# Where a tile's projections stand, and how two heads' score products are interleaved, in a two-layer attention kernel

## The chip, the core and the metric

The kernel runs on one core of a Trainium2 chip. The time is device microseconds of one execution: 1648.38 us is the median of three runs before the change (1647.94 to 1650.31). Within a core, TensorE (PE) multiplies matrices into PSUM, VectorE (DVE), ScalarE (ACT) and GpSimd (POOL) work on what stands in PSUM and SBUF, and semaphores order them. Each engine takes its own instructions in order.

## The reference

Two transformer layers on 2 sequences of 1024 tokens with 128 features, each an attention and a feed-forward part. Cut to the attention, which fills most of the time:

```python
qkv = inputs @ W_qkv
scores = jnp.einsum('bhqd,bhkd->bhqk', q, k) / math.sqrt(HEAD_DIM)
scores = scores + bias[None]
scores = jnp.where(causal[None, None], scores, -jnp.inf)
attn = jax.nn.softmax(scores, axis=-1)
out = jnp.einsum('bhqk,bhkd->bhqd', attn, v)
return out.transpose(0, 2, 1, 3).reshape(B, S, Q_DIM) @ W_out
```

Layer 0 has 32 query heads on 16 key/value heads, 64 wide, and the bias (ALiBi); layer 1 has 16 query heads on 16 key/value heads and no bias. A gated feed-forward part stands between the two layers, and a mixture of experts at the end.

## The kernel before

The class `Attention` runs a layer as one pipeline. A **unit** is two heads of one sequence: 32 units in layer 0 and 16 in layer 1. A unit has eight query **tiles** of 128 rows (`QT = 8`). **Step** `s` works on tile `t = s % 8` of unit `u = s // 8`, and every engine walks the same list of steps, each with its own part. The order inside a step is written out by hand in `tensor`, `scalar`, `vector` and `gpsimd`; PE's is: transposes of the tile three steps back (`turn(e, 0)`, `LAG = 3`), `scores(s)`, the second group of transposes (`turn(e, 1)`, for tiles 4 to 7 alone), the output product `out(q)`, the projection `project(u, m)`, and the products with V (`values`).

- **Projection.** `project(u, m)` makes 512 columns of K (m = 0, 2) or Q (m = 1, 3) of a unit: three 512-column products into one PSUM bank. ACT copies the bank as the high part (`split_hi`), and DVE subtracts to get the low part (`a_Kl`, `a_Ql`). Before, one projection stands at the end of each of the tiles 0 to 3.
- **Scores.** A tile needs one chunk of up to 512 key columns in tiles 0 to 3 and two in tiles 4 to 7. Each chunk takes three products per head (Qh·Kh, Qh·Kl, Ql·Kh). Head 0 uses rows 0 to 63 of the array and head 1 rows 64 to 127; their products are issued alternately. `core.S[h]` holds 1024 columns (two banks) per head. Before, tiles 0 to 3 alternate between the two banks, so that their scores wait for the maximum of two tiles back (`freed = s - 2`).
- **Maximum, exponential, norm.** DVE's `most(s, h)` adds the bias, takes the maximum and frees the bank (`maxed`); ACT's `exp` follows; DVE's `recip(s - 2)` gives the reciprocals of the row sums, and POOL's `norm` multiplies both heads' rows by them (`normed`), which the transposes of the step after wait for.
- **The ring.** Transposes, output products and (before) projections share three PSUM banks, TP0, TP1 and PJ, in turn. A fill waits until the fill three before it has been moved out (`wait_emptied(r - 3)`), by ACT or by DVE.
- **Values and output.** `values` collects four tiles' results in bank O, ACT copies it (`o_copied`), and `out(q)` multiplies it by the output weights. Before, `out` stands at tile 0 and tile 1.

Of the kernel before, what the change touches and what calls it, by code (L numbers as in the profile page):

```python
# [202 lines left out]
class Attention:  # L203
# [3 lines left out]
    def __init__(self, core, ctx, name, nq, w_q, w_k, w_out, slopes):  # L207
        nc = core.nc
        self.core, self.nq, self.name = core, nq, name
        self.w_q, self.w_k, self.w_out, self.slopes = w_q, w_k, w_out, slopes  # L210
        self.alibi = slopes is not None
        self.pairs = nq * KVH // 2
        self.units = BATCH * self.pairs
        self.n = self.units * QT

        def sb(n, shape, dt=F32):
            return ctx.enter_context(nc.sbuf_tensor(f"{name}_{n}", shape, dt))

# [12 lines left out]
        self.raw_loaded = [sem(f"raw_loaded{k}") for k in range(2)]  # L231
        self.w_o_loaded = [sem(f"w_o_loaded{k}") for k in range(2)]
        self.scaled = sem("scaled")
        self.hi_ready = sem("hi_ready")
        self.w_ready = sem("w_ready")
        self.filled = sem("filled")
        self.act_moved = sem("act_moved")
        self.dve_moved = sem("dve_moved")
        self.scored = sem("scored")
        self.maxed = sem("maxed")  # L240
        self.exped = sem("exped")
        self.split_hi = sem("split_hi")
        self.valued = sem("valued")
        self.o_copied = sem("o_copied")
        self.recip_done = sem("recip_done")
        self.normed = sem("normed")
        self.count_ring()
# [18 lines left out]


    def projected(self, s):
        u, t = (s + 6) // QT, s % QT
        if t > 3 or not 0 <= u < self.units:  # L270
            return None
        return u, {2: 0, 3: 1, 0: 2, 1: 3}[t]

    def split_of(self, u, m):
        if m == 0:
# [14 lines left out]
        return q, (2 * part, 2 * part + 1) if q % 2 else (part, part + 1)  # L290

    def outed(self, s):
        for late in (10, 13):
            q = (s - LAG - late) // 4
            if 0 <= q < self.n // 4 and s == 4 * q + LAG + late and late == (10 if q % 2 else 13):
                return q
        return None

# [3 lines left out]
    def count_ring(self):  # L302


        self.fill, self.emptied = {}, []
        done = {"act": 0, "dve": 0}

        def add(key, engine, parts=1):
            self.fill[key] = len(self.emptied)
            done[engine] += parts  # L310
            self.emptied.append((engine, done[engine]))

        self.split = {}
        for m in range(2):
            self.split[0, m] = len(self.split)
            add(("project", 0, m), "dve")
        for s in self.steps():
            e = s - LAG
            for c in self.chunks(e):
                add(("turn", e, c, 0), "act")  # L320
                add(("turn", e, c, 1), "dve")
            if (q := self.outed(s)) is not None:
                add(("out", q), "dve")
            if pj := self.projected(s):
                self.split[pj] = len(self.split)
                add(("project", *pj), "dve")

    def bank(self, r):
        return self.core.ring[r % 3]
# [38 lines left out]
    def pool_weights(self, pool, p):  # L368


        nc, k = self.core.nc, p % 2
        pool.wait_ge(self.raw_loaded[k], 48 * (p // 2 + 1))
        if self.alibi:
            for h in range(2):
                cols = self.raw[k][:, 0, h * D:(h + 1) * D]
                nc.gpsimd.tensor_scalar(cols, cols, 1.0 / float(self.slopes[2 * p + h]), 0.0, ALU.mult, ALU.add)\
                    .then_inc(self.scaled, 1)
            pool.wait_ge(self.scaled, 2 * p + 2)
        if p >= 2:
            pool.wait_ge(self.filled, self.fill["project", 2 * (p - 2) + 1, 3] + 1)  # L380
# [28 lines left out]
    def tensor(self, pe):  # L409
        nc, core, n = self.core.nc, self.core, self.n  # L410

        def project(u, m):
            p, b, k = u // BATCH, u % BATCH, (u // BATCH) % 2
            part, half = 1 - m % 2, m // 2
            r = self.fill["project", u, m]
            tok = slice(b * SEQ + half * 512, b * SEQ + (half + 1) * 512)
            if m == 0:
                wait(pe, self.w_ready, p + 1)
            self.wait_emptied(pe, r - 3)
            out = self.bank(r)  # L420
            nc.tensor.matmul(out[:], self.w_hi[k][:, part, :], self.xh[:, tok], start=True, stop=False)
            nc.tensor.matmul(out[:], self.w_lo[k][:, part, :], self.xh[:, tok], start=False, stop=False)
            nc.tensor.matmul(out[:], self.w_hi[k][:, part, :], self.xl[:, tok], start=False, stop=True)\
                .then_inc(self.filled, 1)

        def scores(s):
            u, t = s // QT, s % QT
            if t % 4 == 0:
                for m in ((0, 1) if t == 0 else (2, 3)):
                    self.wait_emptied(pe, self.fill["project", u, m])  # L430
            for c in self.chunks(s):
                freed = s - 2 if t in (1, 2, 3) or (t == 4 and c == 0) else s - 1
                k0, k1 = c * 512, min((c + 1) * 512, (t + 1) * P)
                kh, kl = self.split_of(u, 2 * c)
                qh, ql = (q[:, t % 4 * P:(t % 4 + 1) * P] for q in self.split_of(u, 1 + 2 * (t // 4)))
                for i, (q, k) in enumerate(((qh, kh), (qh, kl), (ql, kh))):
                    for h in range(2):
                        if i == 0:
                            wait(pe, self.maxed, 2 * freed + h + 1)
                        rows = slice(h * D, (h + 1) * D)  # L440
                        col = (t % 2) * 512 if t < 4 else k0
                        mm = nc.tensor.matmul(core.S[h][:, col:col + k1 - k0], q[rows, :], k[rows, 0:k1 - k0],  # L442
                                              start=(i == 0), stop=(i == 2))
            mm.then_inc(self.scored, 1)

        def turn(e, c):

# [44 lines left out]
        for s in self.steps():  # L492
# [7 lines left out]
                turn(e, 1)  # L500
            if (q := self.outed(s)) is not None:
                out(q)
            if pj := self.projected(s):
                project(*pj)
            q, tiles = self.values_due(s)
            for k in tiles:
# [4 lines left out]
    def scalar(self, act):  # L511
        nc, core, n = self.core.nc, self.core, self.n

        def project(u, m):
            r = self.fill["project", u, m]
            wait(act, self.filled, r + 1)
            nc.scalar.activation(self.split_of(u, m)[0][:], self.bank(r)[:], ACT.Copy).then_inc(self.split_hi, 1)

        def exp(e, h):
            nk = (e % QT + 1) * P  # L520
# [19 lines left out]
        for s in self.steps():  # L540
# [2 lines left out]
                move(s - LAG, 0)  # L543
            if 0 <= s - 1 < n:
                exp(s - 1, 1)
            if 1 in turns:
                move(s - LAG, 1)
            if s < n:
                exp(s, 0)
            if pj := self.projected(s):  # L550
# [10 lines left out]
    def vector(self, dve):  # L561
        nc, core, n = self.core.nc, self.core, self.n

        def project(u, m):
            r = self.fill["project", u, m]
            hi, lo = self.split_of(u, m)
            wait(dve, self.split_hi, self.split[u, m] + 1)
            nc.vector.tensor_tensor(lo[:], self.bank(r)[:], hi[:].bitcast(F32), ALU.subtract)\  # L568
                .then_inc(self.dve_moved, 1)

        def most(s, h):
            t, p = s % QT, s // (BATCH * QT)
            nk = (t + 1) * P
            if h == 0:
                wait(dve, self.scored, s + 1)
# [5 lines left out]
            col = (t % 2) * 512 if t < 4 else 0  # L581
            nc.vector.tensor_tensor_reduce(  # L582
                out=self.prob[h][s % 4][:, 0:nk], in0=core.S[h][:, col:col + nk], in1=self.rel[:, SEQ - nk:SEQ],
                scale=-slope / 8, scalar=3e38, op0=ALU.add, op1=ALU.min,
                accum_out=self.neg_max[:, h, s % 4:s % 4 + 1]).then_inc(self.maxed, 1)

# [27 lines left out]
        for m in range(2):  # L614
            project(0, m)
        for s in self.steps():
            if s >= 1 and (pj := self.projected(s - 1)):
                project(*pj)
            if 0 <= s - 2 < n:
                recip(s - 2)  # L620
# [7 lines left out]
                move(s - LAG, 1)  # L628
            if (q := self.outed(s)) is not None:
                add(q)  # L630


def attention_layer(core, name, nq, w_q, w_k, w_v, w_out, slopes, x_in=None, bo=None):
# [527 lines left out]
```

## Time and profile before

| | before |
|---|---|
| median of three runs | 1648.38 us |
| the profiled execution | 1647.16 us, of which the span of its instructions is 1645.40 us |
| PE busy | 1483.0 us, 90% of the span |
| DVE, ACT, POOL busy | 69%, 67%, 37% |
| mean granted TensorE clock | 0.973 of full speed |

"Busy" is the time in which at least one instruction of an engine ran. A matmul's row lasts longer than the array is taken by it, so the start of the next matmul says more than the length of a row. The two attention loops fill about 50 to 1015 us and 1100 to 1600 us of the span, and the unit that the rows below show comes around every 29.92 us (tile 3's scores start at 501.32 us and again at 531.24 us).

### The profile page before, as it was taken

The numbers are of one execution on the slowest core, as the hardware profiler recorded it, in microseconds if no ns is written. First come the engines' busy times: TensorE is split into PE (matmuls) and PEld (weight loads), VectorE is DVE, ScalarE is ACT, GpSimd is POOL, SyncE is SP. The second block draws the span as 40 slices with busy tenths as digits, with TensorE's granted clock in tenths as the row PEclk, the third lists the DMA queues.
The fourth block names the chain that finished last, engine by engine and source line by source line (L and its number), as shares of the span: only waits on it lengthen the run. The fifth ranks groups of instructions, "written<-read, shape, count | busy, mean of one in ns | idle before, by whom it ended". The sixth has DMA issues, their size and how long they took to land. (4 is left out here: it accounts for less than half of the span.)

```text
span 1645.4 us, 38995 instructions
## 1 busy us (share of the span) xinstructions
PE 1483.0 (90%) x14462; PEld 957.6 (58%) x14462; DVE 1136.3 (69%) x3007; ACT 1095.3 (67%) x2610; POOL 616.0 (37%) x868
## 2 busy tenths in 40 slices
PE   5899999999999999999999997868999999999982
PEld 4556656566566565565665654555566665665652
DVE  5677777777777777777777775456777777777753
ACT  4667767777677677776776775246676776776752
POOL 2344444344444443444444432013434444434330
PEclk9999999999999999999999998988999999999995
DMA  1000000000000000000000000000000000000000
GB/s 48 5 2 6 7 2 6 7 1 7 6 2 6 7 2 6 6 7 2 6 6 2 3 2 16 12 11 5 1 6 7 2 6 6 2 7 3 1 2 27
DMA packets 19440, 10.99 MB, mean 7 GB/s; under 512 B 7849, under 2 KB 18994, under 8 KB 19250
## 3 DMA queue, kind: packets, MB, share of 16 engines
q1 hardware_dynamic: 19250, 8.47, 1.9%
q8 instruction: 118, 1.93, 0.5%
q14 instruction: 72, 0.59, 0.1%
HBM read 7.41 MB, written 1.05 MB: 5 GB/s over the span
## 5 line engine op out<-in xcount | busy, mean ns | idle before, releaser
L398 POOL TENSOR_SCALAR a_prob<-a_prob,a_recip 128x128 f32<-128x128 f32 (+7 forms) x768 | 566.3, 751 | 902.1 <-DVE a_recip L602 901.5
L525 ACT ACTIVATE a_prob<-a_prob,a_neg_max 128x128 f32<-128x128 f32 (+7 forms) x768 | 592.3, 771 | 203.8 <-DVE a_neg_max L582 203.8
L582 DVE CUSTOM_DVE_ANT_0 a_prob<-scores,a_rel 128x128 f32<-128x128 f32 (+7 forms) x768 | 549.3, 752 | 136.1 <-PE scores L442 136.1
L473 PE MATMUL O<-a_PT,a_V 128*64 128x512 f32 (+3 forms) x2304 | 435.5, 500 | 1.7 <-ACT a_PT L534 1.7
L458 PEld LDWEIGHTS TP<-ident,a_prob 64*128 64x128 f32 x4956 | 284.2, 138 | 207.7 <-issue 169.7
L458 PE MATMUL TP<-ident,a_prob 64*128 64x64 f32 x4956 | 365.2, 231 | 32.5 <-DVE a_Kl L568 19.5
L534 ACT ACTIVATE a_PT<-TP 128x512 f32<-128x512 f32 (+3 forms) x470 | 239.5, 510 | 102.2 <-PE TP L458 83.0
L442 PE MATMUL scores<-a_Kh,a_Qh 64*128 64x512 f32 (+3 forms) x1152 | 281.1, 393 | 28.0 <-DVE a_neg_max L582 24.9
L473 PEld LDWEIGHTS O<-a_PT,a_V 128*64 128x64 f32 x2304 | 141.6, 136 | 187.1 <-issue 157.3
L442 PE MATMUL scores<-a_Kl,a_Qh 64*128 64x512 f32 (+3 forms) x1152 | 241.3, 351 | 0.0
L442 PE MATMUL scores<-a_Kh,a_Ql 64*128 64x512 f32 (+3 forms) x1152 | 233.9, 345 | 0.0
L593 DVE COPY a_PT<-TP 128x512 f32<-128x512 f32 (+3 forms) x384 | 187.8, 489 | 55.2 <-PE TP L458 55.1
L458 PE MATMUL PJ<-ident,a_prob 64*128 64x64 f32 x1956 | 184.4, 229 | 1.7 <-POOL a_prob L398 1.1
L442 PEld LDWEIGHTS scores<-a_Kh,a_Qh 64*128 64x128 f32 x1152 | 146.1, 193 | 60.8 <-DVE a_neg_max L582 42.6
L458 PEld LDWEIGHTS PJ<-ident,a_prob 64*128 64x128 f32 x1956 | 148.9, 138 | 44.7 <-issue 39.2
L525 ACT ACTIVATION_READ_ACCUMULATOR a_prob<-a_prob,a_neg_max 128x1 f32 x768 | 146.7, 191 | 0.0
L593 DVE COPY a_PT<-PJ 128x512 f32<-128x512 f32 (+2 forms) x192 | 128.4, 669 | 23.9 <-PE PJ L458 20.0
L442 PEld LDWEIGHTS scores<-a_Kh,a_Ql 64*128 64x128 f32 x1152 | 137.5, 186 | 9.6
L442 PEld LDWEIGHTS scores<-a_Kl,a_Qh 64*128 64x128 f32 x1152 | 133.9, 187 | 7.6
L486 PE MATMUL PJ<-a_w_o,a_o_sb 128*128 128x128 f32 x736 | 105.1, 286 | 3.1
L486 PEld LDWEIGHTS PJ<-a_w_o,a_o_sb 128*128 128x128 f32 x736 | 89.1, 191 | 11.0 <-issue 7.9
L611 DVE TENSOR_TENSOR x<-PJ,x 128x512 f32<-128x512 f32 x92 | 63.6, 692 | 37.4 <-PE PJ L486 37.4
(147 smaller groups left out, 1288.8 us busy)
## 6 DMA issues: line engine op xcount, KB each, us to landing
x<-L_attn_inputs SPq DMA_DIRECT2D x4, 256.0 KB, 3.8
a_raw<-L_attn_W_qkv SPq DMA_DIRECT2D x16, 64.0 KB, 2.0
a_raw<-L_attn_W_qkv SPq DMA_DIRECT2D x32, 32.0 KB, 1.9
a_w_o<-L_attn_W_out SPq DMA_DIRECT2D x16, 64.0 KB, 1.9
out<-x SPq DMA_DIRECT2D x1, 1024.0 KB, 6.1
a_wv<-L_attn_W_qkv SPq DMA_DIRECT2D x1, 512.0 KB, 5.5
a_wv<-L_attn_Wv SPq DMA_DIRECT2D x1, 512.0 KB, 4.7
a_raw<-L_attn_Wq SPq DMA_DIRECT2D x8, 64.0 KB, 2.1
```

Of the source, the lines that this page charges most:

```text
L398: nc.gpsimd.tensor_scalar(p, p, self.recip[:, h, e % 4:e % 4 + 1], 0.0, ALU.mult, ALU.add)\
L442: mm = nc.tensor.matmul(core.S[h][:, col:col + k1 - k0], q[rows, :], k[rows, 0:k1 - k0], start=(i == 0), stop=(i == 2))
L458: mm = nc.tensor.transpose(self.bank(rs[half])[:, col:col + D], self.prob[h][e % 4][rows, k * P:(k + 1) * P], core.ident[rows, rows])
L473: mm = nc.tensor.matmul(core.O[h * D:(h + 1) * D, lo:512], self.V[:, b * QT + k, j * D:(j + 1) * D], self.PT[g][:, h, k, lo:512], start=(k ...
L486: mm = nc.tensor.matmul(self.bank(r)[:, k * C:(k + 1) * C], self.o_sb[q % 2][:, k * P:(k + 1) * P], self.w_o[p % 2][:], start=True, stop=True)
L525: nc.scalar.activation(p[:, 0:nk], p[:, 0:nk], ACT.Exp, bias=self.neg_max[:, h, e % 4:e % 4 + 1], scale=-1.0, accum_out=self.row_sum[:, h, ...
L534: nc.scalar.activation(self.PT[t // 4][:, :, 4 * c:4 * c + nk, q0:q0 + D], self.bank(r)[:, 0:2 * nk * D].rearrange("p (h k q) -> p h k q", ...
L582: nc.vector.tensor_tensor_reduce(out=self.prob[h][s % 4][:, 0:nk], in0=core.S[h][:, col:col + nk], in1=self.rel[:, SEQ - nk:SEQ], scale=-s ...
L593: nc.vector.tensor_copy(self.PT[t // 4][:, :, 4 * c:4 * c + nk, q0:q0 + D], self.bank(r)[:, 0:2 * nk * D].rearrange("p (h k q) -> p h k q" ...
L611: nc.vector.tensor_tensor(x, self.bank(r)[:].rearrange("p (n c) -> p n c", c=C), x, ALU.add)\
```

## The change

Three things change. The projections leave the ring: they go into the second bank of each head's scores, which tiles 0 to 3 now leave free (their scores always use the first bank, and so wait for the maximum of one tile back), and two of them stand together at tile 0 and two at tile 2. The output products move from tiles 0 and 1 to tiles 2 and 0 (six steps earlier for the first half of a unit's queries, one step for the second). In tiles 5 to 7 head 1's products start three behind head 0's, and each head signals its own scores. In the diff's last four pieces, ACT copies the first of two projections behind `exp(s, 0)` and the second a step later behind `exp(s - 1, 1)`, and DVE takes the first at the start of a step, ahead of `recip`, and the second at its end.

```diff
     def projected(self, s):
         u, t = (s + 6) // QT, s % QT
-        if t > 3 or not 0 <= u < self.units:
-            return None
-        return u, {2: 0, 3: 1, 0: 2, 1: 3}[t]
+        if t not in (0, 2) or not 0 <= u < self.units:
+            return ()
+        return ((u, 2), (u, 3)) if t == 0 else ((u, 0), (u, 1))
...
     def outed(self, s):
-        for late in (10, 13):
+        for late in (7, 9):
             q = (s - LAG - late) // 4
-            if 0 <= q < self.n // 4 and s == 4 * q + LAG + late and late == (10 if q % 2 else 13):
+            if 0 <= q < self.n // 4 and s == 4 * q + LAG + late and late == (9 if q % 2 else 7):
                 return q
...
-            self.wait_emptied(pe, r - 3)
-            out = self.bank(r)
+            if half == 0:
+                wait(pe, self.split_lo, self.split_count(u, m) - 2 + 1)
+            elif u > 0:
+                wait(pe, self.maxed, 2 * (QT * u - 1) + m % 2 + 1)
+            else:
+                wait(pe, self.split_lo, self.split_count(u, m) - 2 + 1)
+            out = core.S[m % 2][:, 512:1024]
...
             for c in self.chunks(s):
-                freed = s - 2 if t in (1, 2, 3) or (t == 4 and c == 0) else s - 1
                 k0, k1 = c * 512, min((c + 1) * 512, (t + 1) * P)
                 kh, kl = self.split_of(u, 2 * c)
                 qh, ql = (q[:, t % 4 * P:(t % 4 + 1) * P] for q in self.split_of(u, 1 + 2 * (t // 4)))
-                for i, (q, k) in enumerate(((qh, kh), (qh, kl), (ql, kh))):
-                    for h in range(2):
-                        if i == 0:
-                            wait(pe, self.maxed, 2 * freed + h + 1)
-                        rows = slice(h * D, (h + 1) * D)
-                        col = (t % 2) * 512 if t < 4 else k0
-                        mm = nc.tensor.matmul(core.S[h][:, col:col + k1 - k0], q[rows, :], k[rows, 0:k1 - k0],
-                                              start=(i == 0), stop=(i == 2))
-            mm.then_inc(self.scored, 1)
+                products += [(c, i, q, k, k0, k1) for i, (q, k) in enumerate(((qh, kh), (qh, kl), (ql, kh)))]
+            lead = 3 if t >= 5 else 0
+            for j in range(len(products) + lead):
+                for h in range(2):
+                    i = j - lead * h
+                    if not 0 <= i < len(products):
+                        continue
+                    c, part, q, k, k0, k1 = products[i]
+                    if part == 0:
+                        wait(pe, self.maxed, 2 * (s - 1) + h + 1)
+                        if t == 4 and c == 1 and h == 0 and u + 1 < self.units:
+                            wait(pe, self.split_lo, self.split_count(u + 1, 1) + 1)
+                    rows = slice(h * D, (h + 1) * D)
+                    mm = nc.tensor.matmul(core.S[h][:, k0:k1], q[rows, :], k[rows, 0:k1 - k0],
+                                          start=(part == 0), stop=(part == 2))
+                    if i == len(products) - 1:
+                        mm.then_inc(self.scored, 1)
...
+            for pj in self.projected(s - 1)[1:]:
+                project(*pj)
...
-            if pj := self.projected(s):
+            for pj in self.projected(s)[:1]:
                 project(*pj)
...
-            if s >= 1 and (pj := self.projected(s - 1)):
+            for pj in self.projected(s - 1)[:1]:
                 project(*pj)
...
+            for pj in self.projected(s - 1)[1:]:
+                project(*pj)
```

PE's order at tile 7's scores, before (`x2` is one product of each head, Kh01 and Kl01 are the first 512 keys, Kh1 and Kl1 the second):

```order
L442 MATMUL scores<-a0_Kh01,a0_Qh1 128x512 [waits a0_maxed] x2
L442 MATMUL scores<-a0_Kl01,a0_Qh1 128x512 x2
L442 MATMUL scores<-a0_Kh01,a0_Ql1 128x512 x2
L442 MATMUL scores<-a0_Kh1,a0_Qh1 128x512 [waits a0_maxed] x2
L442 MATMUL scores<-a0_Kl1,a0_Qh1 128x512 x2
L442 MATMUL scores<-a0_Kh1,a0_Ql1 128x512 x2
```

And now, at the same place:

```order
L452 MATMUL scores<-a0_Kh01,a0_Qh1 128x512 [waits a0_maxed]
L452 MATMUL scores<-a0_Kl01,a0_Qh1 128x512
L452 MATMUL scores<-a0_Kh01,a0_Ql1 128x512
L452 MATMUL scores<-a0_Kh1,a0_Qh1 128x512 [waits a0_maxed]
L452 MATMUL scores<-a0_Kh01,a0_Qh1 128x512 [waits a0_maxed]
L452 MATMUL scores<-a0_Kl1,a0_Qh1 128x512
L452 MATMUL scores<-a0_Kl01,a0_Qh1 128x512
L452 MATMUL scores<-a0_Kh1,a0_Ql1 128x512
L452 MATMUL scores<-a0_Kh01,a0_Ql1 128x512
L452 MATMUL scores<-a0_Kh1,a0_Qh1 128x512 [waits a0_maxed]
L452 MATMUL scores<-a0_Kl1,a0_Qh1 128x512
L452 MATMUL scores<-a0_Kh1,a0_Ql1 128x512
```

The first three products are head 0's alone, the next six alternate between the heads, and the last three are head 1's alone; before, all twelve stood in pairs.

PE's order behind the second group of transposes at tile 0, now (o_sb1 is the half unit that ended last; before, o_sb0 stood here, and one projection, into TP0):

```order
L497 MATMUL PJ<-a0_w_o0,a0_o_sb1 128x128 [waits a0_dve_moved,a0_o_copied]
L497 MATMUL PJ<-a0_w_o0,a0_o_sb1 128x128 x3
L425 MATMUL scores<-a0_xh,a0_w_hi1 128x512 [waits a0_maxed]
L426 MATMUL scores<-a0_xh,a0_w_lo1 128x512
L427 MATMUL scores<-a0_xl,a0_w_hi1 128x512
L425 MATMUL scores<-a0_xh,a0_w_hi1 128x512 [waits a0_maxed]
L426 MATMUL scores<-a0_xh,a0_w_lo1 128x512
L427 MATMUL scores<-a0_xl,a0_w_hi1 128x512
```

The second projection came here from tile 1, whose output product went to tile 2.

ACT's order from tile 0's exponential of head 0 (prob00) to the copy of O, now; before, the copy into Qh1 stood two rows further down, just ahead of the copy into o_sb0:

```order
L536 ACTIVATE a0_prob00,a0_row_sum<-a0_prob00,a0_neg_max 128x128 [waits a0_recip_done,a0_maxed]
L527 ACTIVATE a0_Kh1<-scores 128x512 [waits a0_projected]
L545 ACTIVATE a0_PT1<-TP0 128x2x4x64 [waits a0_filled]
L536 ACTIVATE a0_prob10,a0_row_sum<-a0_prob10,a0_neg_max 128x128 [waits a0_recip_done,a0_maxed]
L527 ACTIVATE a0_Qh1<-scores 128x512 [waits a0_projected]
L545 ACTIVATE a0_PT1<-PJ 128x2x3x64 [waits a0_filled]
L536 ACTIVATE a0_prob01,a0_row_sum<-a0_prob01,a0_neg_max 128x256 [waits a0_recip_done,a0_maxed]
L570 ACTIVATE a0_o_sb0<-O 128x512 [waits a0_filled,a0_valued]
```

The copy of the second projection's high part now stands ahead of the move of tile 6's second group (PJ).

## Rows read from the trace of the kernel before

**Rows 1.** Busy time by stretch: us, then each engine's busy us and instructions, clock

```profile
100.00:1000.00 900.00, 854.66 (x8802) 545.50 (x8799) 657.32 (x1747) 639.49 (x1504) 378.49 (x538) 1.00 0.02 5
```

**Rows 2.** PE's waits from 100 to 1000 us: total us, times, longest

```profile
PE scores L442 <- DVE a_neg_max L582: 14.4, 30, 0.5
PE TP L458 <- DVE a_Kl L568: 12.6, 30, 0.4
PE PJ L421 <- DVE a_Kl L568: 11.0, 29, 0.4
```

**Rows 3.** Timeline of PE, tile 3: start us, us, instruction, [idle before]

```profile
501.32 0.47 PE L442 MATMUL scores<-a_Kh,a_Qh 64*128 64x512 f32 x1
...
502.70 0.50 PE L421 MATMUL PJ<-a_xh,a_w_hi 128*128 128x512 f32 x1 [0.38 <-DVE a_Kl L568]
503.04 0.39 PE L422 MATMUL PJ<-a_xh,a_w_lo 128*128 128x512 f32 x1
503.27 0.40 PE L423 MATMUL PJ<-a_xl,a_w_hi 128*128 128x512 f32 x1
503.60 1.94 PE L473 MATMUL O<-a_PT,a_V 128*64 128x512 f32 x8
```

**Rows 4.** Timeline of PE, tile 3 of layer 1's last unit, without a projection

```profile
1569.37 0.47 PE L442 MATMUL scores<-a_Kh,a_Qh 64*128 64x512 f32 x1
...
1570.30 1.94 PE L473 MATMUL O<-a_PT,a_V 128*64 128x512 f32 x8
```

**Rows 5.** Timeline of PE, tile 5's first products

```profile
509.15 0.48 PE L442 MATMUL scores<-a_Kh,a_Qh 64*128 64x512 f32 x2
509.47 0.39 PE L442 MATMUL scores<-a_Kl,a_Qh 64*128 64x512 f32 x2
509.70 0.40 PE L442 MATMUL scores<-a_Kh,a_Ql 64*128 64x512 f32 x2
```

**Rows 6.** Timeline of PE, tile 7, from its scores to its values

```profile
515.27 0.48 PE L442 MATMUL scores<-a_Kh,a_Qh 64*128 64x512 f32 x1
516.23 0.50 PE L442 MATMUL scores<-a_Kh,a_Qh 64*128 64x512 f32 x1 [0.48 <-DVE a_neg_max L582]
...
517.49 0.39 PE L442 MATMUL scores<-a_Kh,a_Ql 64*128 64x512 f32 x1
...
517.93 1.72 PE L473 MATMUL O<-a_PT,a_V 128*64 128x512 f32 x8
```

**Rows 7.** Timeline of PE, tile 0's scores to tile 2's scores

```profile
520.11 0.57 PE L442 MATMUL scores<-a_Kh,a_Qh 64*128 64x128 f32 x2
...
521.37 1.16 PE L486 MATMUL PJ<-a_w_o,a_o_sb 128*128 128x128 f32 x8
522.38 0.50 PE L421 MATMUL TP<-a_xh,a_w_hi 128*128 128x512 f32 x1
...
523.80 0.36 PE L442 MATMUL scores<-a_Kh,a_Qh 64*128 64x256 f32 x1
...
525.51 1.13 PE L486 MATMUL PJ<-a_w_o,a_o_sb 128*128 128x128 f32 x8
...
527.27 0.87 PE L473 MATMUL O<-a_PT,a_V 128*64 128x256 f32 x8
528.07 0.27 PE L458 MATMUL TP<-ident,a_prob 64*128 64x64 f32 x1
...
528.59 0.42 PE L442 MATMUL scores<-a_Kh,a_Qh 64*128 64x384 f32 x2
```

**Rows 8.** Timeline of PE's weight loads, tile 0's second group of transposes

```profile
520.98 0.32 PEld L458 LDWEIGHTS TP<-ident,a_prob 64*128 64x128 f32 x7 [0.23 <-ACT a_PT L534]
```

**Rows 9.** Timelines of ACT, DVE and POOL from tile 0's projection to tile 7's norm

```profile
523.38 0.60 ACT L517 ACTIVATE a_Kh<-TP 128x512 fp32r<-128x512 f32 x1 [0.67 <-PE TP L423]
524.62 0.16 DVE L602 RECIPROCAL a_recip<-a_row_sum 128x2 f32<-128x2 f32 x1
524.87 2.22 POOL L398 TENSOR_SCALAR a_prob<-a_prob,a_recip 128x1024 f32<-128x1024 f32 x2 [2.20 <-DVE a_recip L602]
```

More of the change, by code:

```diff
@@ L241, in __init__ @@
         self.exped = sem("exped")
+        self.projects = sem("projected")
         self.split_hi = sem("split_hi")
+        self.split_lo = sem("split_lo")
         self.valued = sem("valued")
@@ L269, in projected, with split_count @@
         u, t = (s + 6) // QT, s % QT
-        if t > 3 or not 0 <= u < self.units:
-            return None
-        return u, {2: 0, 3: 1, 0: 2, 1: 3}[t]
+        if t not in (0, 2) or not 0 <= u < self.units:
+            return ()
+        return ((u, 2), (u, 3)) if t == 0 else ((u, 0), (u, 1))
+    def split_count(self, u, m):
+        return 4 * u + m
     def split_of(self, u, m):
@@ L311, in add @@
             self.emptied.append((engine, done[engine]))
[L313 to L316, printed above, removed]
         for s in self.steps():
@@ L379, in pool_weights @@
         if p >= 2:
-            pool.wait_ge(self.filled, self.fill["project", 2 * (p - 2) + 1, 3] + 1)
+            pool.wait_ge(self.projects, self.split_count(2 * (p - 2) + 1, 3) + 1)
         nc.gpsimd.tensor_copy(self.w_hi[k][:], self.raw[k][:]).then_inc(self.hi_ready, 1)
@@ L414, in project @@
             part, half = 1 - m % 2, m // 2
-            r = self.fill["project", u, m]
             tok = slice(b * SEQ + half * 512, b * SEQ + (half + 1) * 512)
@@ L418, in project @@
                 wait(pe, self.w_ready, p + 1)
-            self.wait_emptied(pe, r - 3)
-            out = self.bank(r)
[L421 to L424, printed above, removed]
+            if half == 0:
[5 more added lines that the diff above has]
+            out = core.S[m % 2][:, 512:1024]
+            nc.tensor.matmul(out, self.w_hi[k][:, part, :], self.xh[:, tok], start=True, stop=False)
+            nc.tensor.matmul(out, self.w_lo[k][:, part, :], self.xh[:, tok], start=False, stop=False)
+            nc.tensor.matmul(out, self.w_hi[k][:, part, :], self.xl[:, tok], start=False, stop=True)\
+                .then_inc(self.projects, 1)
         def scores(s):
@@ L428, in scores @@
             if t % 4 == 0:
-                for m in ((0, 1) if t == 0 else (2, 3)):
-                    self.wait_emptied(pe, self.fill["project", u, m])
+                wait(pe, self.split_lo, self.split_count(u, 1 if t == 0 else 3) + 1)
+            products = []
             for c in self.chunks(s):
-                freed = s - 2 if t in (1, 2, 3) or (t == 4 and c == 0) else s - 1
                 k0, k1 = c * 512, min((c + 1) * 512, (t + 1) * P)
@@ L502, in tensor @@
                 out(q)
-            if pj := self.projected(s):
+            for pj in self.projected(s):
                 project(*pj)
@@ L514, in project @@
         def project(u, m):
-            r = self.fill["project", u, m]
-            wait(act, self.filled, r + 1)
-            nc.scalar.activation(self.split_of(u, m)[0][:], self.bank(r)[:], ACT.Copy).then_inc(self.split_hi, 1)
+            wait(act, self.projects, self.split_count(u, m) + 1)
+            nc.scalar.activation(self.split_of(u, m)[0][:], core.S[m % 2][:, 512:1024], ACT.Copy)\
+                .then_inc(self.split_hi, 1)
         def exp(e, h):
@@ L549, in scalar @@
                 exp(s, 0)
-            if pj := self.projected(s):
+            for pj in self.projected(s)[:1]:
                 project(*pj)
@@ L564, in project @@
         def project(u, m):
-            r = self.fill["project", u, m]
             hi, lo = self.split_of(u, m)
-            wait(dve, self.split_hi, self.split[u, m] + 1)
-            nc.vector.tensor_tensor(lo[:], self.bank(r)[:], hi[:].bitcast(F32), ALU.subtract)\
-                .then_inc(self.dve_moved, 1)
+            wait(dve, self.split_hi, self.split_count(u, m) + 1)
+            nc.vector.tensor_tensor(lo[:], core.S[m % 2][:, 512:1024], hi[:].bitcast(F32), ALU.subtract)\
+                .then_inc(self.split_lo, 1)
         def most(s, h):
@@ L573, in most @@
             nk = (t + 1) * P
-            if h == 0:
-                wait(dve, self.scored, s + 1)
+            wait(dve, self.scored, 2 * s + h + 1)
             if s >= 4:
@@ L580, in most @@
             slope = float(self.slopes[2 * p + h]) if self.alibi else 1.0
-            col = (t % 2) * 512 if t < 4 else 0
             nc.vector.tensor_tensor_reduce(
-                out=self.prob[h][s % 4][:, 0:nk], in0=core.S[h][:, col:col + nk], in1=self.rel[:, SEQ - nk:SEQ],
+                out=self.prob[h][s % 4][:, 0:nk], in0=core.S[h][:, 0:nk], in1=self.rel[:, SEQ - nk:SEQ],
                 scale=-slope / 8, scalar=3e38, op0=ALU.add, op1=ALU.min,
```

2 lines of the change are left out of this document (removed).

## The prediction

> **What bounds the kernel now.** I read the busy times by stretch first. In the 900 us of layer 0's loop PE is busy for 854.66 us, at a granted clock of 1.00, which is the 2.4 GHz level; DVE has 657, ACT 639 and POOL 378 [rows 1]. So PE sets the pace, and a change counts by what it does to PE's own row of work and to PE's waits. The waits come second: three kinds matter, each once in a unit of 29.92 us, at 14.4, 12.6 and 11.0 us over 30 units [rows 2], together 1.27 us a unit. One is for a maximum (tile 7's scores), two are for a projection's low part, which still holds a bank of the ring (tile 1's transposes, tile 3's projection). Third, the timeline of PE, by the starts of its matmuls, since a matmul's row is longer than the time that it takes from the next one.
>
> **A lone head's products.** A pair of 512-column products, one of each head, starts 0.32 us and then 0.23 us after the pair before it [rows 5]: the two heads' halves of the array work side by side. One 512-column product on the whole array also takes 0.23 us to the next, from 503.04 to 503.27 [rows 3]. A product whose partner head is not there should therefore save nothing: it takes the slot of a pair. With head 1 three behind, tiles 5 to 7 need three slots more, 3 x 0.23 = 0.69 us each. In tiles 5 and 6 no wait for a maximum shows before, so there this is bare cost: +1.38 us a unit. I take half a slot as its lower end (0.115, if a lone product streamed as fast as the two of a pair do on average); this is the second rival below.
>
> **Tile 7.** Before, head 0's first product starts at 515.27, head 1's must wait until 516.23, and the values start at 517.93: 2.66 us [rows 6]. Now head 1's first product stands fourth, 0.32 + 0.23 + 0.23 = 0.78 us after head 0's, and tile 7 itself starts 0.69 us later behind tile 6; so it is wanted 1.47 us after the old start of the tile, and the maximum was there after 0.96 us. That wait goes, with 0.5 us to spare. Head 1's six products end their slots as before: the last starts at 0.78 + 5 x 0.23 = 1.93, and from the last product to the values it is 0.44 us (517.49 to 517.93): 2.37 us, so -0.29 us.
>
> **Tile 3.** Scores to values take 2.28 us with the projection and its wait [rows 3], and 0.93 us in the last unit, which has no projection [rows 4]: -1.35 us.
>
> **Tile 2.** It keeps one projection, and gets a second one and an output product. A projection that follows another should take three slots, 0.69 us (0.78 if its first has the 0.32 us gap). The output product took 1.01 us at tile 0 (521.37 to 522.38); at tile 1 it took 1.76 us with a projection (525.51 to 527.27) [rows 7], and a projection alone is 0.90 us (502.70 to 503.60) [rows 3], so it may be 0.86 us. I take 0.95: +1.64 us (1.55 to 1.79).
>
> **Tiles 0 and 1.** From tile 0's scores to tile 2's it is now 528.59 - 520.11 = 8.48 us [rows 7]. By PE's own work the new stretch goes so, counted from tile 0's scores: tile 1's scores at 3.69 + 0.69 (the second projection) = 4.38. Tile 1's second group of transposes needs a bank that ACT empties after the first group. At tile 0 that wait ended 0.87 us after the scores' start (520.98) [rows 8], and the other seven transposes took until 521.37, 0.39 us; tile 1 has eleven left, 0.39 to 0.61 us, say 0.50. So 5.75 us. Values 0.80 us (527.27 to 528.07), and tile 7's sixteen transposes 0.52 us (528.07 to 528.59): tile 2's scores could start at 7.07.
>
> But tile 7's transposes need POOL's norm. Its chain starts at the first projection (522.38, 2.27 us after tile 0's scores, unchanged): ACT's copy at 523.38, DVE's low part, then the reciprocal at 524.62, which stands behind that low part on DVE, and POOL from 524.87 for 2.22 us [rows 7, 9]. In the same count POOL ends at 4.76 + 2.22 = 6.98; with 0.09 us for the signal (the reciprocal ended at 524.78, POOL began at 524.87) it is 7.07. Before, PE was held up by tile 1's output product and projection and came later than that. Now head 1's transposes of tile 7 are wanted at 6.55 + 0.26 = 6.81. So **a new wait of 0.26 us** appears on PE, for POOL, and tile 2's scores start at 7.07 + 0.26 = 7.33. The stretch gives 7.33 - 8.48 = -1.15 us (-1.41 without the wait). Behind POOL's norm nothing else waits, and behind the waiting PE stands the rest of tile 2.
>
> **What is hidden.** Tiles 1 to 4 now wait for the maximum of one tile back. The shortest distance is tile 1's scores to tile 2's, 7.33 - 4.38 = 2.95 us, with maxima over 256 columns; tile 7's wait came behind maxima over 896 columns. I cost it at nothing; one such wait as long as tile 7's would be 0.96 - 0.32 = 0.64 us. The second high part on ACT now stands ahead of the move of tile 6's second group and of O's copy: 0.60 us [rows 9] of work earlier in ACT's order. By the same count ACT is done with both moves just before PE asks, so nothing, with the third rival as the other end. The copies themselves are as many as before, and no DMA moves.
>
> **The sum.** Per unit: +1.38 (tiles 5 and 6) - 0.29 (tile 7) - 1.15 (tiles 0, 1) + 1.64 (tile 2) - 1.35 (tile 3) = **+0.23 us**. The two layers have 48 units; the first and last of each layer differ, so I count 46: +10.6 us. On the profiled execution (1647.16 us) that is 1657.8; it stands 1.2 us under the median of the runs, which I leave in the range. Forecast: 1658 us. In other words, nearly all that the projections' move gives back (-0.86 with the new wait, tiles 0 to 3) is spent on slots with one head in tiles 5 and 6.
>
> Low ends together (no wait for POOL, output product 0.86): 0.23 - 0.26 - 0.09 = -0.12 us a unit, 1642 us. High ends (second projection at tile 2 0.78, output 1.01): +0.38, 1665 us.
>
> **Rivals.**
>
> *The norm is there in time.* If POOL's chain ends 0.26 us earlier, or ACT and DVE get to the first projection sooner, PE does not wait at tile 2. Then a unit costs -0.03 us: 1646, no change, and with the other terms low 1642, just faster. It decides at 6.81 us after tile 0's scores. For it: ACT waited 0.67 us for that projection, so it is free early. Against it: the chain hangs on PE's own projection, which does not move, and each of its links has its row [rows 9].
>
> *Lone products overlap.* If a product without a partner takes 0.115 us, the nine more slots of a unit cost 1.04 instead of 2.07 us and a unit gains 0.80 us: 1610 us, clearly faster. Against it: 0.23 us for one product on the whole array [rows 3]. It would decide as soon as a lone slot is under 0.20 us (0.23 / 9 = 0.026 us less). The Trainium skill bears on this one: its page "TensorE: Matmul & The Clock Gate", section "Back-to-back issue gap", gives 131 ns for each 512-column matmul in a sustained stream, and about 216 ns for one alone; by the 131 ns, an estimate from that page, the nine slots would cost 1.18 us and the time would be about 1617 us. By that rule the trace disagrees: a stream of three such products here runs at 0.23 us, near the page's other figure.
>
> *ACT comes late.* If ACT, with the second high part ahead of the move of tile 6's second group, falls behind, tile 7's transposes wait for the bank, up to the 0.60 us of that copy less the 0.26 us that POOL's wait hides anyway: 0.34 us more a unit, 0.57 in all, 1647 + 46 x 0.57 = 1673 us. It decides if that move ends later than 6.81 us after tile 0's scores. For it: ACT already held a bank too long at tile 0 [rows 8]. Against it: ACT is busy 71% of the stretch [rows 1].
>
> **Chances.** What three runs of this kernel can tell from no change is about 0.2%, 3.3 us. My forecast 0.52 (slower). The norm in time 0.27, of which same 0.18 and faster 0.09. Lone products overlap 0.06 (faster). ACT late 0.12 (slower). Something else that gains 0.03 (faster). So faster 0.18, same 0.18, slower 0.64. The range that leaves out the overlap and the outer part of ACT's lateness is 1642 to 1672 us; the forecast's own is 1650 to 1666.
>
> **What would show it.** In the new profile: tiles 5 and 6 from the first product to the values 0.69 us longer, with three starts 0.23 us apart for one head at either end; no wait for a maximum at tile 7 and 2.37 us there; 0.93 us at tile 3; no waits of PE for a low part; and in their place a wait of tile 7's transposes for POOL of about 0.26 us in each unit, so that tile 2's scores start 7.33 us after tile 0's. The forecast is wrong if lone products are closer than 0.23 us, if the waits at tiles 1 to 4 for a maximum appear, or if tile 7's transposes wait for ACT instead of POOL, and for longer.

## The result, and the profile after

The changed kernel takes 1590.3 us (median of four runs, 1590.03 to 1592.92) against 1648.2 us before: a ratio of 0.9653, 95% interval 0.9639 to 0.9668, so 58 us faster. The forecast was 1658 us.

The page's first part, of the changed kernel:

```profile
span 1588.3 us, 39035 instructions
PE 1477.6 (93%) x14462; PEld 993.9 (63%) x14462; DVE 1145.0 (72%) x3007; ACT 1089.3 (69%) x2610; POOL 613.6 (39%) x868
```

PE did as many products as before (14462) in nearly as much busy time; what went is mostly time between them. The busy time in 100 to 960 us, layer 0's loop (answers to [rows 1]; the columns are PE, PEld, DVE, ACT and POOL, then the granted clock):

```profile
100.00:960.00 860.00, 844.17 (x8717) 563.80 (x8718) 657.49 (x1729) 629.48 (x1495) 372.83 (x534) 1.00 0.02 5
```

PE is now busy 844 of 860 us, 98%, where it was 855 of 900, 95%; the clock is the same 1.00. PE's waits in the same stretch (answers to [rows 2]):

```profile
PE TP L469 <- ACT a_PT L545: 9.5, 39, 0.3
PE PJ L469 <- ACT a_PT L545: 4.9, 20, 0.3
```

All three kinds of before are gone from the list. In their place PE waits twice a unit for ACT, which empties a bank of the ring ahead of the second group of transposes at tiles 0 and 1; 14.4 us in all, against 38.0.

The timeline of PE through one unit of the changed kernel (answers to [rows 3, 5, 6, 7]); L452 are score products, L484 values, L497 the output product, L425 the first product of a projection:

```profile
485.08 1.94 PE L484 MATMUL O<-a_PT,a_V 128*64 128x512 f32 x8
...
490.64 0.53 PE L452 MATMUL scores<-a_Kh,a_Qh 64*128 64x512 f32 x2
490.95 0.51 PE L452 MATMUL scores<-a_Kl,a_Qh 64*128 64x512 f32 x2
...
491.97 1.72 PE L484 MATMUL O<-a_PT,a_V 128*64 128x512 f32 x8
...
494.14 0.54 PE L452 MATMUL scores<-a_Kh,a_Qh 64*128 64x512 f32 x2
...
495.64 0.87 PE L484 MATMUL O<-a_PT,a_V 128*64 128x256 f32 x8
...
496.96 0.47 PE L452 MATMUL scores<-a_Kh,a_Qh 64*128 64x512 f32 x1
497.27 0.39 PE L452 MATMUL scores<-a_Kl,a_Qh 64*128 64x512 f32 x1
497.50 0.39 PE L452 MATMUL scores<-a_Kh,a_Ql 64*128 64x512 f32 x1
497.74 0.57 PE L452 MATMUL scores<-a_Kh,a_Qh 64*128 64x512 f32 x2
...
499.51 1.73 PE L484 MATMUL O<-a_PT,a_V 128*64 128x512 f32 x8
...
501.69 0.31 PE L452 MATMUL scores<-a_Kh,a_Qh 64*128 64x128 f32 x2
...
502.57 0.27 PE L469 MATMUL PJ<-ident,a_prob 64*128 64x64 f32 x1 [0.27 <-ACT a_PT L545]
...
508.88 0.42 PE L452 MATMUL scores<-a_Kh,a_Qh 64*128 64x384 f32 x2
...
513.00 0.48 PE L452 MATMUL scores<-a_Kh,a_Qh 64*128 64x512 f32 x2
...
513.88 1.51 PE L484 MATMUL O<-a_PT,a_V 128*64 128x512 f32 x6
```

A unit now comes around in 513.88 - 485.08 = 28.80 us against 29.92, 1.12 us less, and 48 units make 54 of the 58 us. Where they come from, term by term (the measured ones from starts in this fence and in the rows of before; tile 2's from the whole timeline of before, where it lasted 2.65 us, and tiles 5 and 6 of before 1.22 and 1.40 us):

| part of a unit | predicted, us | measured, us |
|---|---|---|
| tile 0's scores to tile 2's | -1.15 | 7.19 - 8.48 = -1.29 |
| tile 2's scores to tile 3's | +1.64 | 4.12 - 2.65 = +1.47 |
| tile 3, scores to values | -1.35 | 0.88 - 2.28 = -1.40 |
| tiles 5 and 6 | +1.38 | 1.33 - 1.22 and 1.50 - 1.40: +0.21 |
| tile 7 | -0.29 | 2.55 - 2.66 = -0.11 |
| sum | +0.23 | -1.12 |

One term fails. At tile 5 head 0's first product starts at 490.64, and the row that begins there holds two products of Kh and Qh. A window that holds the second of them alone (491.12 to 491.15) gives its start:

```profile
490.67 0.50 PE L452 MATMUL scores<-a_Kh,a_Qh 64*128 64x512 f32 x1
```

This is head 1's first product. The program has it behind three more of head 0's, and it started 0.03 us after head 0's first, ahead of head 0's second (490.95). The lone slots that were to cost 0.69 us are not there. The 0.11 us that tile 5 did lose goes with a small lag of head 1 that grows along the tile: the row of two at 490.95 is 0.12 us longer than a single product's 0.39. At tile 7 they are: three rows of one product each, 496.96 to 497.50, and 0.23 us between the second and the third.

Tile 7's wait for the maximum did not go either. DVE's row for head 1's maximum of tile 6, in the changed kernel's timeline of all engines:

```profile
496.67 1.09 DVE L592 CUSTOM_DVE_ANT_0 a_prob<-scores,a_rel 128x896 f32<-128x896 f32 x1
```

It ends at 497.76, 0.80 us after tile 7's scores began, so head 1 still starts late; a window that holds its first product alone (498.14 to 498.16) shows it:

```profile
497.81 0.50 PE L452 MATMUL scores<-a_Kh,a_Qh 64*128 64x512 f32 x1
```

Its wait is in no list, because head 0's products run meanwhile.

### The profile page after: what moved, and what is told of

The parts are those of the page before. It is cut to its first block and busy times, and to the rows that moved or that the text cites. A ratio compares the mean times of both kernels' runs of the same rounds, so it can differ in the third digit from the quotient of the medians.

```text
span 1588.3 us, 39035 instructions
## 1 busy us (share of the span) xinstructions
PE 1477.6 (93%) x14462; PEld 993.9 (63%) x14462; DVE 1145.0 (72%) x3007; ACT 1089.3 (69%) x2610; POOL 613.6 (39%) x868
## 5 line engine op out<-in xcount | busy, mean ns | idle before, releaser
L484 PE MATMUL O<-a_PT,a_V 128*64 128x512 f32 (+3 forms) x2304 | 433.8, 498 | 0.0
L452 PE MATMUL scores<-a_Kh,a_Qh 64*128 64x512 f32 (+3 forms) x1152 | 272.5, 393 | 4.4 <-DVE a_Ql L580 2.8
L603 DVE COPY a_PT<-TP 128x512 f32<-128x512 f32 (+3 forms) x384 | 212.3, 553 | 87.5 <-PE TP L469 85.3
L545 ACT ACTIVATE a_PT<-TP 128x512 f32<-128x512 f32 (+3 forms) x385 | 188.0, 488 | 125.9 <-PE TP L469 68.7
L452 PE MATMUL scores<-a_Kl,a_Qh 64*128 64x512 f32 (+3 forms) x1152 | 251.0, 348 | 0.0
L469 PE MATMUL PJ<-ident,a_prob 64*128 64x64 f32 x2296 | 241.0, 231 | 10.5 <-ACT a_PT L545 8.3
L452 PE MATMUL scores<-a_Kh,a_Ql 64*128 64x512 f32 (+3 forms) x1152 | 249.1, 344 | 0.0
L484 PEld LDWEIGHTS O<-a_PT,a_V 128*64 128x64 f32 x2304 | 140.3, 136 | 171.3 <-issue 124.1
L469 PEld LDWEIGHTS PJ<-ident,a_prob 64*128 64x128 f32 x2296 | 180.2, 138 | 83.7 <-issue 59.4
L452 PEld LDWEIGHTS scores<-a_Kh,a_Ql 64*128 64x128 f32 x1152 | 155.2, 186 | 13.2
L452 PEld LDWEIGHTS scores<-a_Kh,a_Qh 64*128 64x128 f32 x1152 | 147.1, 190 | 25.0 <-DVE a_Ql L580 4.0
L452 PEld LDWEIGHTS scores<-a_Kl,a_Qh 64*128 64x128 f32 x1152 | 151.7, 187 | 4.3
L603 DVE COPY a_PT<-PJ 128x384 f32<-128x384 f32 (+2 forms) x192 | 106.3, 554 | 44.1 <-PE PJ L469 42.0
L545 ACT ACTIVATE a_PT<-PJ 128x512 f32<-128x512 f32 (+3 forms) x191 | 92.9, 486 | 60.0 <-PE TP L469 53.1
L580 DVE TENSOR_TENSOR a_Kl<-scores,a_Kh 128x512 fp32r<-128x512 f32 x96 | 66.4, 692 | 67.6 <-ACT a_Kh L527 67.6
L527 ACT ACTIVATE a_Kh<-scores 128x512 fp32r<-128x512 f32 x96 | 57.3, 597 | 59.6 <-PE scores L427 59.5
```

The lines of the kernel that those rows point to most:

```text
L452: mm = nc.tensor.matmul(core.S[h][:, k0:k1], q[rows, :], k[rows, 0:k1 - k0], start=(part == 0), stop=(part == 2))
L469: mm = nc.tensor.transpose(self.bank(rs[half])[:, col:col + D], self.prob[h][e % 4][rows, k * P:(k + 1) * P], core.ident[rows, rows])
L484: mm = nc.tensor.matmul(core.O[h * D:(h + 1) * D, lo:512], self.V[:, b * QT + k, j * D:(j + 1) * D], self.PT[g][:, h, k, lo:512], start=(k ...
L527: nc.scalar.activation(self.split_of(u, m)[0][:], core.S[m % 2][:, 512:1024], ACT.Copy)\
L545: nc.scalar.activation(self.PT[t // 4][:, :, 4 * c:4 * c + nk, q0:q0 + D], self.bank(r)[:, 0:2 * nk * D].rearrange("p (h k q) -> p h k q", ...
L580: nc.vector.tensor_tensor(lo[:], core.S[m % 2][:, 512:1024], hi[:].bitcast(F32), ALU.subtract)\
```

## The experiments

**Theory A**: PE does not start products strictly in the program's order. A product whose half of the array is free starts ahead of earlier products that are still waiting for the other half, as long as no signal that it waits for is missing. **Theory B**, the prediction's: products start in the program's order, and the gain came from somewhere else.

**No head ahead.** The lead is taken out; everything else of the change stays.

```diff
-            lead = 3 if t >= 5 else 0
+            lead = 0
```

> The changed kernel with the two heads' products in pairs again at tiles 5 to 7 (no head ahead); projections, output products and the signal for each head stay. Theory A (a product whose half of the array is free starts ahead of earlier products that wait for the other half, so that head 1's products ran beside head 0's whatever the program's order): tiles 5 and 6 from 1.33 and 1.50 us back to about 1.22 and 1.40, tile 7 back from 2.55 to about 2.66 because head 1's wait for the maximum blocks the products behind it, together about -0.1 us a unit: about 1585 us. Theory B (products start in the order in which the program has them, as the prediction had it): tiles 5 and 6 lose three slots of 0.23 us each, tile 7 gains 0.29, -1.09 us a unit: about 1540 us.

Measured: 1585.9 us, ratio to before 0.9624 (0.9604 to 0.9645). Theory B is out by 46 us. PE's timeline:

```profile
604.69 0.48 PE L452 MATMUL scores<-a_Kh,a_Qh 64*128 64x512 f32 x2
...
605.91 1.72 PE L484 MATMUL O<-a_PT,a_V 128*64 128x512 f32 x8
...
610.81 0.48 PE L452 MATMUL scores<-a_Kh,a_Qh 64*128 64x512 f32 x1
611.76 0.49 PE L452 MATMUL scores<-a_Kh,a_Qh 64*128 64x512 f32 x1 [0.47 <-DVE a_neg_max L592]
...
613.43 1.72 PE L484 MATMUL O<-a_PT,a_V 128*64 128x512 f32 x8
```

Tile 5 is back at 1.22 us, and tile 7's wait is back in the list of waits, but tile 7 takes 2.62 us against 2.55 with the lead. The lead thus costs 0.21 us at tiles 5 and 6 and gives 0.07 us back at tile 7 (by which way, "Tile 7" says below). The whole is 4 us faster than with the lead, which the two intervals against before do not quite separate.

**The lead alone.** The kernel before with the new order of products at tiles 5 to 7 and the signal for each head; projections and output products as before.

```diff
-                for i, (q, k) in enumerate(((qh, kh), (qh, kl), (ql, kh))):
-                    for h in range(2):
...
+            lead = 3 if t >= 5 else 0
+            for j in range(len(products) + lead):
+                for h in range(2):
+                    i = j - lead * h
...
-            if h == 0:
-                wait(dve, self.scored, s + 1)
+            wait(dve, self.scored, 2 * s + h + 1)
```

> The kernel before, with only the three products ahead at tiles 5 to 7 and the signal for each head; projections and output products stay where they were. Theory A: tiles 5 and 6 +0.1 us each, tile 7 -0.1 us, so about 1650 us, no change that can be told from 1648. Theory B: +1.38 - 0.29 = +1.09 us a unit, about 1698 us.

Measured: 1651.6 us, ratio 1.0024 (1.0009 to 1.0038): 4 us slower, not 50. With the run before it, the change splits: the projections and output products, with the signal for each head, are worth 62 us, and the lead costs some 4 us on either kernel (without the lead in the changed kernel 4 us less, not quite clear of noise; with it in the kernel before 4 us more, clear of it).

**Head 1 held back.** In tiles 5 and 6 head 1's first product also waits for a signal from head 0's second one, so that the lag that the program names really comes about.

```diff
+                    if t in (5, 6) and h == 1 and i == 0:
+                        wait(pe, self.ahead, 2 * u + t - 4)
...
+                    if t in (5, 6) and h == 0 and i == 1:
+                        mm.then_inc(self.ahead, 1)
```

> The changed kernel, and in tiles 5 and 6 head 1's first product also waits for a signal that head 0's second product gives at its end, about 0.75 us behind head 0's first start: the lag of three products that the program's order names is then enforced. Theory A: tiles 5 and 6 get the three lone slots that they did not have, 1.9 and 2.1 us instead of 1.33 and 1.50, about +1.2 us a unit: about 1645 us, near the forecast of 1658. Theory B: head 1's first product already started there, nothing changes: 1590 us.

Measured: 1627.3 us, ratio 0.9872 (0.9854 to 0.9891): 37 us more than the changed kernel, where theory B expected none. PE's timeline at tiles 5 and 7 (a row of two can hold products of both heads and widths: head 1's first is the second product of the rows at 622.19 and at 629.21):

```profile
621.41 0.47 PE L455 MATMUL scores<-a_Kh,a_Qh 64*128 64x512 f32 x1
621.72 0.39 PE L455 MATMUL scores<-a_Kl,a_Qh 64*128 64x512 f32 x1
621.95 0.39 PE L455 MATMUL scores<-a_Kh,a_Ql 64*128 64x512 f32 x1
622.19 0.54 PE L455 MATMUL scores<-a_Kh,a_Qh 64*128 64x256 f32 x2
...
623.47 1.72 PE L489 MATMUL O<-a_PT,a_V 128*64 128x512 f32 x8
...
629.21 0.71 PE L455 MATMUL scores<-a_Kh,a_Qh 64*128 64x512 f32 x2
...
631.12 1.08 PE L489 MATMUL O<-a_PT,a_V 128*64 128x512 f32 x4
```

Now the three lone products show, and tile 5 takes 2.06 us, 0.73 more than in the changed kernel. My expectation of 1645 us missed what this gives back: tile 7 takes 1.91 us, 0.64 less, because it starts later behind tile 6's maxima. The prediction's tile 7 was to take 2.37 us, with head 1's first product fourth; here, with the maximum earlier still, that product again starts ahead of three of head 0's, and tile 7 is shorter than drawn.

**How far ahead.** Head 1's products stand four, and in another run six, behind head 0's.

```diff
-            lead = 3 if t >= 5 else 0
+            lead = 4 if t >= 5 else 0
```

> The changed kernel with head 1's products four behind head 0's at tiles 5 to 7. Theory A with a reach of three (a product may start ahead of at most three earlier ones that wait): with three behind, head 1's first product passes exactly three; with four it must wait until head 0's second product starts, and with six it waited until the third or fourth. So tiles 5 and 6 go from 1.33 and 1.50 us to about 1.56 and 1.73, and tile 7 gives back up to 0.29 us because it starts later behind its maximum: 1600 to 1611 us. Theory A with a farther reach (four or five): no lag, tiles 5 and 6 as with three, 1590 us within 5.

> The changed kernel with head 1's products six behind head 0's at tiles 5 to 7, so that all of head 0's stand ahead of all of head 1's. Theory A: if what stands ahead is still within reach, head 1's first product at tiles 5 and 6 still starts some 0.1 us behind head 0's first, and the time stays at 1590 us within 5; if the reach ends sooner, the lag at tiles 5 and 6 grows by 0.23 us for each place out of reach. Theory B: head 0's six and head 1's six products run one after the other: against three ahead in that theory's own count 0.35 us more at tile 5, 0.53 at tile 6 and 0.69 at tile 7, about 1662 us.

Measured: 1601.0 us with four (ratio 0.971, 0.969 to 0.9731) and 1617.9 us with six (0.9816, 0.9798 to 0.9834). Tile 5 with four behind (at the second chunk of keys a product has 256 columns, so head 1's first is told by its 512):

```profile
610.48 0.47 PE L452 MATMUL scores<-a_Kh,a_Qh 64*128 64x512 f32 x1
610.79 0.39 PE L452 MATMUL scores<-a_Kl,a_Qh 64*128 64x512 f32 x1
610.80 0.49 PE L452 MATMUL scores<-a_Kh,a_Qh 64*128 64x512 f32 x1
...
612.03 1.73 PE L484 MATMUL O<-a_PT,a_V 128*64 128x512 f32 x8
```

And with six behind:

```profile
620.33 0.47 PE L452 MATMUL scores<-a_Kh,a_Qh 64*128 64x512 f32 x1
620.64 0.39 PE L452 MATMUL scores<-a_Kl,a_Qh 64*128 64x512 f32 x1
620.88 0.39 PE L452 MATMUL scores<-a_Kh,a_Ql 64*128 64x512 f32 x1
620.88 0.50 PE L452 MATMUL scores<-a_Kh,a_Qh 64*128 64x512 f32 x2
...
622.12 1.73 PE L484 MATMUL O<-a_PT,a_V 128*64 128x512 f32 x8
```

With three behind, head 1's first product starts with head 0's first; with four, at 610.80 with head 0's second; with six, at 620.88 with head 0's third, not the fourth as well as I had allowed. In each case three of head 0's products stand ahead of it that have not started. The lags are the same, within 0.01 us, at tiles 5 and 6 of the 40 units compared in each trace. So three is the reach for these products. Tile 5 takes 1.33, 1.55 (610.48 to 612.03) and 1.79 us (620.33 to 622.12) with three, four and six: each place beyond the reach costs about 0.23 us. With six only one more product stands ahead of head 1's first than with four, since a tile has six of each head.

**The new wait for POOL.** In the changed kernel's timeline of all engines, head 0's last transposes of tile 7, and head 1's first:

```profile
508.39 0.22 PE L469 MATMUL PJ<-ident,a_prob 64*128 64x64 f32 x1
...
508.61 0.27 PE L469 MATMUL PJ<-ident,a_prob 64*128 64x64 f32 x1
```

Others of that group follow one another by 0.06 us (508.33 to 508.39), here it is 0.22. POOL's norm of tile 7 ends just before:

```profile
506.34 2.21 POOL L398 TENSOR_SCALAR a_prob<-a_prob,a_recip 128x1024 f32<-128x1024 f32 x2 [2.94 <-DVE a_recip L612]
```

506.34 + 2.21 = 508.55. To test it, the reciprocal that starts POOL is taken earlier on DVE:

```diff
-            if 0 <= s - 2 < n:
-                recip(s - 2)
...
             if 1 in turns:
                 move(s - LAG, 1)
+            if 0 <= s - 1 < n:
+                recip(s - 1)
```

> The changed kernel with DVE's reciprocal of a tile taken at the end of the step after it, ahead of the output's sum and of the next projection's low part, in place of behind them. If tile 7's norm on POOL is what holds tile 2's transposes (the new wait of the prediction, 0.16 us in the trace), that wait goes: tile 0's scores to tile 2's from 7.19 to about 7.03 us, about 1583 us. If something else sets that distance (ACT's moves out of the ring), nothing changes: 1590 us.

Measured: 1580.0 us, ratio 0.9591 (0.9573 to 0.9608), 10 us less. Tile 0's scores to tile 2's take 620.06 - 613.07 = 6.99 us in place of 7.19:

```profile
613.07 0.30 PE L452 MATMUL scores<-a_Kh,a_Qh 64*128 64x128 f32 x2
...
620.06 0.42 PE L452 MATMUL scores<-a_Kh,a_Qh 64*128 64x384 f32 x2
```

0.20 us in 48 units is 9.6 us, the gain that was measured. The wait that the prediction named is real, and it is POOL's.

**Projections ahead of the second transposes**, with the early reciprocal, and in the last run also with the lead at tile 7 alone (`lead = 3 if t == 7 else 0`).

```diff
+            for pj in self.projected(s):
+                project(*pj)
             if 1 in turns:
                 turn(e, 1)
             if (q := self.outed(s)) is not None:
                 out(q)
-            for pj in self.projected(s):
-                project(*pj)
```

> As the run with the early reciprocal, and the two projections of tiles 0 and 2 stand ahead of the second group of transposes, right behind the scores. That group waits 0.4 to 0.5 us for a bank that ACT empties; the projections need no bank of the ring and should fill that wait: 0.3 us at tile 0 and 0.3 at tile 2, about -0.6 us a unit more, 1583 - 28 = about 1555 us. If the order of ACT (its copy of the projection stands behind the move of that group) hands the delay on to the low part and so to POOL, the gain is lost at tile 2's transposes: 1575 to 1590 us.

> As the run before it, with head 1 three behind at tile 7 alone, pairs at tiles 5 and 6. Theory A: tiles 5 and 6 give back 0.1 us each, and tile 7 keeps what it has or loses 0.1, so 0 to -9 us against the run with early projections. Theory B, which has lone slots at tiles 5 and 6: -63 us.

Measured: 1573.9 us (ratio 0.9551, 0.953 to 0.9572) and 1567.9 us (0.9513, 0.9497 to 0.9529), the fastest of all and 22 us under the changed kernel. The second step gives the 6 us that theory A allows. The first gives 6 of the 28 us that I expected. The last run's timeline at tile 2 shows the wait filled, and the time lost again:

```profile
616.43 0.33 PE L452 MATMUL scores<-a_Kh,a_Ql 64*128 64x384 f32 x2
616.69 0.50 PE L425 MATMUL scores<-a_xh,a_w_hi 128*128 128x512 f32 x1
...
618.28 0.71 PE L469 MATMUL TP<-ident,a_prob 64*128 64x64 f32 x16
618.92 1.16 PE L497 MATMUL PJ<-a_w_o,a_o_sb 128*128 128x128 f32 x8
620.01 0.34 PE L469 MATMUL TP<-ident,a_prob 64*128 64x64 f32 x4
```

The sixteen transposes take 0.64 us without a wait; in the run with the early reciprocal alone they took 0.91 (620.67 to 621.58). But from the output product to transposes it is now 1.09 us (618.92 to 620.01), where from the output product to a projection it was 0.91 (621.58 to 622.49), and from tile 2's scores to what follows them 0.70 us (615.99 to 616.69), where it was 0.61 (620.06 to 620.67): work on the whole array and work on its halves alternate twice more. So tile 2 gains nothing, and the gain is tile 0's: its scores to tile 2's take 6.77 us (609.22 to 615.99) in place of 6.99. The other way to lose it that the expectation named, a delay handed on to POOL, does not show: tile 7's sixteen transposes take 0.52 us (615.47 to 615.99) without a gap. The Trainium skill's page "TensorEngine Tiling (Array Packing)", section "Key Properties", says that a change of tiling mode drains the engine; the rows agree in direction, 0.09 and 0.18 us at the two places, but no run here takes the switch by itself, so this cause is not shown.

## Why the prediction was wrong

The step that failed stands under "A lone head's products": "A product whose partner head is not there should therefore save nothing: it takes the slot of a pair." The price of a lone slot was right, 0.23 us, as tile 7 and the held run show. What was wrong was that the order written in the program makes head 0's products lone. At tiles 5 and 6 head 1's products started beside head 0's (490.67 beside 490.64), so the term of +1.38 us measured +0.21, which is 1.17 of the 1.35 us a unit between forecast and result. Taking the lead out changed 4 us, where the prediction's terms for tiles 5 to 7 together would have given 50; forcing the lag cost 37.

I took for granted that PE starts products in program order; the introduction says of every engine that it takes its own instructions in order. At tiles 5 to 7 of the kernel before the heads alternate and nothing has a reason to pass, but the trace of before had a sign of it. At tile 3 the program has tile 0's transposes ahead of the scores, and yet head 0's first score product started ahead of the last of them:

```profile
501.32 0.47 PE L442 MATMUL scores<-a_Kh,a_Qh 64*128 64x512 f32 x1
501.35 0.22 PE L458 MATMUL TP<-ident,a_prob 64*128 64x64 f32 x1
```

The rival "Lone products overlap" had the right sign, with a chance of 0.06, and the wrong mechanism: 512-column products on one half still follow one another by 0.23 us (497.27 to 497.50); they are simply not lone. The Trainium skill's page "TensorE: Matmul & The Clock Gate", section "The mechanism", states that matmuls start and end in program order, without reordering. The trace disagrees: with four behind, head 1's first product starts at 610.80, ahead of three that the program has before it. The measurement decides. Whether products also end out of order is not shown, since the ends in the profile are modelled.

**Tile 7** (-0.29, measured -0.11). The step leaned on tile 6 being 0.69 us longer, so that the maximum would be in time. Tile 6 grew by 0.10 only, so head 1's first product came 0.85 us after the tile's start (497.81) in place of 0.96, and the values 1.70 us behind it in both kernels. The gain of 0.11 us is that earlier maximum; the order at tile 7 itself gave nothing. The last run has the lead at tile 7 alone, with tile 6 at its old length, and its tile 7 takes 2.63 us, where the run with no lead has 2.62:

```profile
604.41 0.47 PE L452 MATMUL scores<-a_Kh,a_Qh 64*128 64x512 f32 x1
...
607.04 1.72 PE L484 MATMUL O<-a_PT,a_V 128*64 128x512 f32 x8
```

Head 0's products run during the wait, but head 1's six still have to follow it. The held run, where tile 6 is longer by 0.74 than in the changed kernel, has the 0.64 us.

**Tiles 0 to 3** went nearly as worked out, 0.36 us a unit better in all. The wait of both projection kinds is gone, tile 3 gives 1.40 us (predicted 1.35), tile 2 costs 1.47 (1.64; the output product took 0.92 for 0.95, the second projection 0.66 for 0.69, and the transposes ahead of tile 3's scores 0.14 us, where they had taken 0.24), tile 0 to tile 2 takes 7.19 us (7.33). POOL's norm did become the new wait, at 0.16 us for 0.26, and taking it away gave its time back. The new waits for a maximum at tiles 1 to 4 cost nothing, as assumed, and the rival "ACT comes late" did not come: ACT's move of tile 6's second group ended 6.35 us after tile 0's scores (507.55 + 0.49), ahead of the 6.81 at which that rival decides. PE's waits for ACT are those for the ring at tiles 0 and 1, the kind that was in the sum.

Without the failed term the same sum would read 0.23 - 1.38 + 0.21 = -0.94 us a unit, 1604 us; the other 0.18 us a unit are tiles 0 to 3, 0.36 lower than the sum had them, less the 0.18 that tile 7 lacks. About 4 us lie outside the units, at the loops' ends, and were not taken apart.

## What to carry to other kernels

When two streams use different halves of the array, the order in which their products are written cost little here (0.1 us a tile) as long as no product had to pass more than three others that had not started; beyond that each place cost a slot, 0.23 us. Other ways to divide the array were not tried. Before pricing a reordering of products, ask which of them the hardware would run side by side anyway, and prove a lag by forcing it with a signal. A lead that was to fill a wait gained nothing here, since the head that waits still had all its six products to go. And moving a transfer out of a shared ring can uncover the next chain: here a reciprocal queued behind unrelated work on DVE, 10 us for one line moved.

## What the runs showed of the hardware

- Products on different halves of the array start out of program order: past three that had not started, with leads of three, four and six (head 1's first starts with head 0's first, second and third).
- A missing signal stops this. Before, at the place of [rows 6], head 0's second product (Kl and Qh), which waits for nothing of its own, started only together with head 1's first, 0.96 us after head 0's first; it stands behind the wait. PE's timeline of the kernel before:

```profile
516.23 0.49 PE L442 MATMUL scores<-a_Kl,a_Qh 64*128 64x512 f32 x1
```

  With head 1's wait three places further back, head 0's products go on.
- A wait that other products of the same engine fill is in no list of waits: at tile 7 of the changed kernel the maximum came 0.80 us after the tile's start, and that shows only as rows of one product where others have two.
